# B'C and turned B ahead of z's projection in the steps that make a group's products

## The edit

In a step that makes a group's products, `gram` with `btok` moves ahead of z's projection on TensorE, the copy of turned B on ScalarE goes right behind the exponentials, and the mask of B'C on VectorE right behind the scaling of x. The order in which the banks are taken follows: x, gram, btok, z, output tile, in place of x, z, gram, btok, output tile. Ahead of the loop the order stays.

```diff
         for k in range(-1, STEPS):
-            for banked in (units_of(k) + [(what, n) for n in gram_in(k) for what in ("gram", "btok")]
-                           + [("out", it) for it in out_tiles(k)]):
+            made = units_of(k)
+            first = len(made) if k < 0 else 1
+            for banked in (made[:first] + [(what, n) for n in gram_in(k) for what in ("gram", "btok")]
+                           + made[first:] + [("out", it) for it in out_tiles(k)]):
                 RINGED[banked] = len(RINGED)
...
                     if k < K:
                         arguments(k)
                         turn_x(k)
+                    for n in gram_in(k):
+                        gram(n)
                     if k + 1 < K:
                         project(("z", k + 1))
                     if k < K:
                         states(k)
                     for unit in bc_units(k):
                         project(unit)
-                    for n in gram_in(k):
-                        gram(n)
                     for i, t in out_tiles(k):
                         project_out(i, t)
...
                     if k < K:
                         exponent(k)
+                    for n in gram_in(k):
+                        copy_btok(n)
                     if 1 <= k <= K:
                         y_high(k - 1)
                         square(k - 1)
...
-                    for n in gram_in(k):
-                        copy_btok(n)
...
                     if k < K:
                         scale_x(k)
+                    for n in gram_in(k):
+                        mask_gram(n)
                     if 1 <= k <= K:
                         gate(k - 1)
...
                     for unit in bc_units(k):
                         conv(unit)
-                    for n in gram_in(k):
-                        mask_gram(n)
```

## The computation

```python
proj = hidden_states @ in_proj_w.T                  # gate z, then x, B, C, then dt
gate, hBC, dt = split(proj)
hBC = silu(causal_conv4(hBC) + conv_b)
x, Bm, Cm = split(hBC)                              # B and C are shared by the 16 heads of a group
...
Gm = einsum('bclhn,bcshn->bclsh', Cch, Bch)         # C'B of a chunk: "B'C" in this kernel
M = Gm * Lmat                                       # Lmat: exp of cumulated A dt, lower triangle
Y_diag = einsum('bclsh,bcshp->bclhp', M, xch)
states = einsum('bclhn,bclhp->bchpn', B_decay, xch) # needs B with tokens on partitions: "turned B"
...
y = (Y_diag + Y_off) + D * x
y = y * rsqrt(mean(y * y) + EPS) * norm_w * silu(gate)
return y @ out_proj_w.T
```

## The kernel as it stood

| | |
|---|---|
| time before, median of 3 runs | 2370.82 us (2368.97 to 2374.73) |
| profiled execution: own time | 2371.82 us |
| profiled execution: span | 2370.1 us, granted clock 0.962 |
| PE busy, whole span | 2198.0 us, 93% |
| DVE, ACT, POOL busy, whole span | 1630.7, 1388.8, 866.0 us |
| window 900 to 1200 us: PE, DVE, ACT busy | 291.49, 224.75, 221.94 us, granted clock 0.99 |
| L1039, mask of B'C on VectorE | 16 times, 0.68 us each |
| L955, copy of turned B on ScalarE | 16 times, 0.48 us each |
| L945, SiLU of z on ScalarE | 128 times, 0.58 us each |

### Profiler output for the unedited kernel

How to read it: one execution, slowest core, us unless ns; L and a number is a source line. 1 busy time by engine, 2 the same in 40 slices (tenths; PEclk the granted TensorE clock), 3 DMA queues, 4 the chain that set the end, 5 groups by cost and what they waited for, 6 DMA issues and landing times. The chain is left out here.

```text
span 2370.1 us, 37238 instructions
## 1 busy us (share of the span) xinstructions
PE 2198.0 (93%) x13426; PEld 1794.9 (76%) x13426; DVE 1630.7 (69%) x2692; ACT 1388.8 (59%) x1856; POOL 866.0 (37%) x616
## 2 busy tenths in 40 slices
PE   5799975999999999999999999999999999959999
PEld 3588863778878787877878787787878787837887
DVE  5655544777777777777777777777777777755554
ACT  1222222767767777776767777777767777712221
POOL 0222200444445353444444344444544444412221
PEclk9799976999999999999999999999999999969999
DMA  1454212323333233332323233332323232234432
GB/s 75 160 160 153 86 42 74 115 81 111 89 89 109 90 101 99 94 97 91 102 91 111 85 107 91 101 102 91 106 86 111 82 111 85 90 116 160 159 118 77
DMA packets 128210, 242.72 MB, mean 102 GB/s; under 512 B 13104, under 2 KB 47792, under 8 KB 127792
## 3 DMA queue, kind: packets, MB, share of 16 engines
q1 hardware_dynamic: 128048, 240.58, 31.9%
HBM read 234.23 MB, written 6.29 MB: 101 GB/s over the span
## 5 line engine op out<-in xcount | busy, mean ns | idle before, releaser
L814 PE MATMUL ring<-m_lnt,w_sb 128*128 128x512 f32 x3456 | 868.9, 401 | 18.4 <-POOL w_sb L1155 18.4
L814 PEld LDWEIGHTS ring<-m_lnt,w_sb 128*128 128x128 f32 x3456 | 641.8, 189 | 160.1 <-POOL w_sb L1155 18.6
L1155 POOL TENSOR_TENSOR w_sb<-w_raw,w_sb 128x512 fp32r<-128x512 f32 x288 | 429.9, 1497 | 459.8 <-ACT w_sb L923 455.6
L891 PE MATMUL ring<-wo,ygs 128*128 128x512 f32 x1536 | 404.5, 414 | 45.6 <-ACT sz L945 43.2
L1032 DVE SCALAR_TENSOR_TENSOR xc<-ring,cw,xc 128x511 f32<-128x511 f32 (+2 forms) x384 | 287.4, 748 | 207.7 <-ACT xc L935 198.6
L891 PEld LDWEIGHTS ring<-wo,ygs 128*128 128x128 f32 x1536 | 293.7, 196 | 114.6 <-ACT sz L945 46.7
L1167 POOL TENSOR_TENSOR ysq<-ysq,y 128x512 f32<-128x512 f32 x128 | 165.2, 1291 | 517.9 <-ACT y L967 517.9
L935 ACT ACTIVATE xc<-ring,cb,cw 128x512 f32<-128x512 f32 x128 | 99.3, 776 | 224.5 <-PE ring L814 224.5
L923 ACT ACTIVATE w_sb<-w_raw 128x512 fp32r<-128x512 f32 x288 | 178.0, 624 | 48.6 <-DMA w_raw<-w_in 48.6
L360 POOL TENSOR_TENSOR f_gu<-f_gu_f,f_gu 128x1024 fp32r<-128x1024 f32 x28 | 67.2, 2401 | 356.6 <-ACT f_gu L385 356.6
L872 PE MATMUL yt<-em,x_dt 128*64 128x128 f32 x2048 | 183.6, 279 | 1.1 <-DVE em L1089 1.1
(11 more groups left out here) (157 smaller groups left out, 3114.1 us busy)
## 6 DMA issues: line engine op xcount, KB each, us to landing
w_raw<-w_in SPq DMA_DIRECT2D x288, 256.0 KB, 4.3
ce<-e_t SPq DMA_DIRECT2D x128, 384.0 KB, 4.2
wo_raw<-w_out SPq DMA_DIRECT2D x128, 256.0 KB, 4.5
f_gu_q<-gu_w SPq DMA_DIRECT2D x28, 512.0 KB, 5.0
f_gu_zr<-gu_z SPq DMA_DIRECT2D x28, 512.0 KB, 5.8
f_gu_sr<-gu_s SPq DMA_DIRECT2D x28, 512.0 KB, 7.1
f_dn_q<-dn_w SPq DMA_DIRECT2D x28, 256.0 KB, 6.6
f_dn_zr<-dn_z SPq DMA_DIRECT2D x28, 256.0 KB, 7.3
```

The source lines that it names most:

```text
L814: mm = nc.tensor.matmul(dst[:], w_sb[:, u % WR, wp, k * P:(k + 1) * P], lnt[:, xp, k, b * S:(b + 1) * S], start=(i == 0), stop=(i == 3 * K ...
L891: mm = nc.tensor.matmul(dst[:], ygs[:, j % OR, yp, t * P:(t + 1) * P], wo[:, j % WOR, wp], start=(m == 0), stop=(m == 3 * HALF - 1))
L1155: nc.gpsimd.tensor_tensor(w_sb[:, u % WR, 1], w_raw[:, u % NR], w_sb[:, u % WR, 0].bitcast(F32), ALU.subtract).then_inc(w_lo, 1)
```

## On the chip

The kernel now needs 2.4% less time.

The kernel after takes 2316.35 us (median of 4 runs, 2316.08 to 2316.54), the kernel before 2372.78 us (2368.97 to 2375.87): a ratio of 0.9763, 95% interval 0.9746 to 0.978, or 56.4 us less. The forecast was 2331 us, between 2325 and 2341: the direction held, the gain was larger than the range allowed.

The account below looks back on a forecast made before the run. The prediction took TensorE to set the pace, its idle time between 430 and 2060 us being nearly all the output tile's wait for z's SiLU: 2370.8 - 43 + 3 = 2331 us, 8 times in 10 between 2325 and 2341.

Parts of the forecast that it names:

- That the wait comes from the order in which the banks are passed on, and vanishes: Output tile in 15 groups: inheriting z's bank makes it wait 2.9 us for z's SiLU; inheriting B'C's bank ends that.
- That the vanished wait is worth 43 us: TensorE before the output tile, 15 groups: removing the wait for z's SiLU takes 43 us off the kernel's time.
- That z would wait for x's convolution 0.1 to 0.3 us in each of 15 groups, 3 us in all: z's projection on TensorE: it now inherits x's bank, a new wait of 0.1 to 0.3 us, say 3 us over 15 groups.
- That B'C and turned B, started earlier, would not be held: TensorE, B'C starting at 1950.4 in z's place: SiLU of B and C (1947.8) and turned B's read-out (1947.9) end before.
- That the copy of turned B and the mask of B'C, moved earlier on ScalarE and VectorE, cost nothing: ScalarE and VectorE: the moves delay each by under 0.7 us, absorbed by later idling; turned B's copy precedes next x by 4 us.
- That x's convolution might slip by over 3 us in every group and give the gain back: Strongest opposing case: z waits over 3 us for x's convolution in each of 15 groups, time about 2373 us; no separate chance.

## Afterwards

### Why the prediction was wrong in its size

**The main cause of the outcome.** In the kernel before, the output tile of each of 15 product steps inherited the PSUM bank of z, and waited 2.7 to 3.5 us for ScalarE's SiLU of z, 43.2 us in all. In 11 of the 15 the granted clock then fell to its lower level (0.57 to 0.69 as the mean of the 4 us from the tile's start, 1.00 in the other four), and the twelve matmuls behind the wait took 4.26 to 4.61 us instead of 3.06. The change gives the tile the bank of B'C, whose mask ended 1.9 us before the tile in a product step near the end. Both costs go: 43.2 us of wait and 16.7 us of the output tiles' busy time, less 4.4 us of new waits, make 55.5, where the spans differ by 55.7 and the medians by 56.4 us. Part of that closeness is chance: the idle time fell by 1.5 us less than these waits say, the busy time by 1.7 us more than the output tiles'.

**That the wait comes from the order in which the banks are passed on, and vanishes: right, and shown.** With the banks alone passed on in another order (and the mask of B'C early enough), TensorE's and ScalarE's lists being as before, the kernel took 2319.45 us instead of 2370.96. With the mask alone of the changed kernel put back to the end of VectorE's step, the tile waited for it 3.1 us, 15 times, and the kernel took 2389.72 us instead of 2316.35.

**That the vanished wait is worth 43 us: the step that failed.** The forecast took 43 us off for the wait, its own length, and put at nothing what the wait did to the matmuls behind it; removing it was worth about 60 us, 43.2 of wait and 16.7 of half clock. With ten unused matmuls put into each wait, so that TensorE was busy while the dependence stayed, the kernel before took 2353.12 us instead of 2370.96: 17.8 us less, with the output tiles busy 388.1 instead of 404.5 us. With the 16.4 or 17.8 us taken off as well, the forecast 2331 becomes 2313 to 2315, close to the measured 2316.35.

The size could have been estimated from the profile before: there the output tiles had a mean of 414 ns a matmul, the projections, of the same shape, 401:

```profile
L814 PE MATMUL ring<-m_lnt,w_sb 128*128 128x512 f32 x3456 | 868.9, 401 | 18.4 <-POOL w_sb L1155 18.4
```

13 ns x 1536 is 20 us, somewhat over the 16.7 that it came to. The forecast showed the timeline of one product step, the last, and that was one of the four where the clock stayed up; any of 11 others would have shown 4.3 to 4.6 us. By the Trainium skill ("TensorE: Matmul & The Clock Gate", section "Part 1: The HAM clock gate"), the clock's gate has two states, and "the default state is throttled, and activity releases the throttle"; its section "HAM oscillation — how this bites in real kernels" has a kernel that stands idle in each turn of its loop and pays for the lower clock anew each time. The trace of the kernel before agrees in part: the granted clock fell to its lower level behind 11 of 15 waits, for 1.2 to 1.55 us each, and stayed up behind four.

**That z would wait for x's convolution 0.1 to 0.3 us in each of 15 groups, 3 us in all: right in kind, the sum near by luck.** TensorE waited for it 3.8 us, but 2.6 of them are in the first product step, where z started at 481.88 and its matmuls took 4.33 us; six others are 0.17 to 0.27 us each, and in eight steps the profile lists no such wait.

**That B'C and turned B, started earlier, would not be held: right but for one step,** the first, where B'C waited 0.6 us for the SiLU of B and C.

**That the copy of turned B and the mask of B'C, moved earlier on ScalarE and VectorE, cost nothing: nothing speaks against it.** TensorE's waits after the change leave 4.4 us for all new ones together; what the two moves add to them was not measured apart. The new place of the copy is also needed: with the copy alone put back the next x waited 0.57 us for it in 14 steps, 7.9 us in all, and the kernel took 2327.7 us, 11.4 us more. The forecast had named this dependence and rightly found the copy early enough: in one product step after the change the copy ends at 1899.99 and the next x starts at 1904.34.

**That x's convolution might slip by over 3 us in every group and give the gain back: it did not.** It held z for 2.6 us in the first product step and for at most 0.27 us in the others.

### What to carry to other kernels

When work of several kinds shares a ring of buffers, look at who inherits whose buffer: here a tile that has no need of z's activation waited for it only because it came three places later. Price a wait of the engine that sets the pace by its length and by the duration of what stands behind it; compare the group's mean with that of the same shape elsewhere, and read several repetitions of the step and not one. Waits of half a microsecond cost their length here; waits of 3 us cost on average some 40% more (43.2 us of wait brought 16.7 us of half clock), and behind all 15 of the 3.13 us waits it was 47.0 us and 22.4.

### What was not expected of the hardware

- Idle stretches of 2.7 to 3.5 us in an otherwise busy TensorE, in the kernel before, were followed by the lower level of the granted clock in 11 of 15 cases. Idle stretches of 3.13 us, with the mask put back, were followed by it in 15 of 15, with tiles of 4.32 to 4.62 us instead of 3.06. Those of 0.4 to 0.6 us in front of an output tile or the next x never were.
- The length alone does not tell which of them do: 2.82 us was followed by a tile of 4.61 us, 2.83 us by one of 3.06. Near 468 us a wait for `x_dec` of 3.39 us in the kernel before was followed by six matmuls in 1.65 us, one of 3.41 us in the kernel after by the same six in 0.94. Shorter waits were followed by the lower level too: behind one of 2.57 us in the kernel after, z's twelve matmuls took 4.33 us (granted clock 0.83 from 480 to 485 us), and with the copy put back, behind one of 1.82 us, 4.44 us (0.75 in the same stretch).
- Added work made a kernel faster: 150 matmuls whose product nobody reads took 17.8 us off, ratio 0.9925.
